# Windowed attention over 32 images: V written to DRAM twice with a skew, and TensorE's program without its loop

### What does this kernel compute?

```
x: 32 x 256 x 56 x 56 f32;  WS = 7, HEADS = 4, DH = 64
xn = group_norm(x, 32 groups)
qk = einsum('bchw,oc->bohw', xn, qk_w)          # 512 outputs: 256 for q, 256 for k
v  = relu(einsum('bchw,oc->bohw', xn, v_w))     # 256 outputs
close   windows: the 8 x 8 blocks of 7 x 7 neighbouring pixels
dilated windows: the 8 x 8 sets of 7 x 7 pixels that lie 8 apart in rows and columns
for both kinds, per window and head (49 tokens of 64 channels):
    o = softmax(q k^T * DH**-0.5) v
out = x + o_close + o_dilated
```

### What does the change do?

V's DRAM image becomes one array, `v_wide`, in which pixels stand with a skew. Every row of V is written twice, the second copy shifted, with runs of 4 (or 3) windows x 128 channels in one piece (2 KB, or 1.5 KB) where it was 512 B before. In this layout a dilated block's 49 tokens lie at one constant step, so `gather` reads straight from `v_wide`; `move`, `v_dil` and their semaphore go, and the gathers of a unit are issued in its fourth step, behind its scatters. So that four neighbouring windows lie together, the close windows of a row are kept with the left four on the even places and the right four on the odd ones; ScalarE's normalisation, GpSimd's `low`, the scores' `tokens` and VectorE's `add` follow this order. The transfers of the residual are issued two steps later. TensorE's program is written out for all images; the other engines keep their loops.

```diff
+SKEW = 17
+Y_STEP = WS * SKEW
+B_STEP = NW * SKEW - 1
+WIDE = Y_STEP * (SIDE - 1) + B_STEP * (2 * WS - 1) + NW
...
-    v_close = nc.dram_tensor("v_close", (2, PIX * P), F32).ap()
-    v_dil = nc.dram_tensor("v_dil", (2, NW * DILATED * P), F32).ap()
+    v_wide = nc.dram_tensor("v_wide", (2, WIDE * P), F32).ap()
...
         def tokens(qk, dil, row, w, h):
             a = (qd if dil else qc)[DH * h:DH * h + DH, qk, row, :]
+            w = w if dil else NW // 2 * (w % 2) + w // 2
...
         def slotted(a, offset):
-            return view(a, offset, [[SLOT, NW], [1, TOK]])
+            return view(a, offset, [[SLOT, 2], [2 * SLOT, NW // 2], [1, TOK]])
...
-            return view(a, SIDE * WS * row + WS * odd, [[2 * WS, SIDE], [1, WS]])
+            return view(a, SIDE * WS * row + SIDE // 2 * odd, [[SIDE, 2 * WS], [1, SIDE // 2]])
...
         def scatter(at, e):
                 unit, r = projected(e)
                 reached(s_vout, at.proj(e))
-                reached(s_out[r % 4], at.unit(unit, 64, 32 * (r // 4)))
-                for odd in range(2):
-                    a = view(v_close[unit % 2:unit % 2 + 1, :], odd * GROUP * P + r * TOK * P, [])
-                    o = bass.AP(a.tensor, a.offset, [[P, TOK], [2 * GROUP * P, NW // 2], [1, P]])
-                    i = vc[SLOT * odd:SLOT * odd + TOK, r, :, :]
-                    sp.dma_start(o, i).then_inc(s_out[r % 4], 16)
+                reached(s_out[r % 4], at.unit(unit, 128, 64 * (r // 4)))
+                if r == 0:
+                    for s in s_in:
+                        reached(s, at.unit(unit - 2, 32, 32))
+                for side in range(2):
+                    for again in range(2):
+                        lo = 1 if again and not side else 0
+                        n = P * (NW // 2 - lo)
+                        a = v_wide[unit % 2:unit % 2 + 1, :]
+                        at_f = Y_STEP * WS * r + NW // 2 * side + lo + again * (WS * B_STEP - 1)
+                        o = bass.AP(a.tensor, a.offset + P * at_f, [[P * Y_STEP, WS], [P * B_STEP, WS], [1, n]])
+                        i = vc[SLOT * side:SLOT * side + TOK, r, lo:, :]
+                        sp.dma_start(o, i).then_inc(s_out[r % 4], 16)
...
-            def move(at, unit):
...
         def gather(at, e):
                 unit, dil, rows = attended(e)
+                for s in s_out:
+                    reached(s, at.unit(unit, 128, 128))
                 for rr in range(2):
                     slot = rows[rr]
                     for odd in range(2):
-                        b = v_dil[unit:unit + 1, :]
-                        i = bass.AP(b.tensor, b.offset + P * (odd * DILATED + WS * rows[rr]),
-                                    [[P * NW, TOK], [2 * DILATED * P, NW // 2], [1, P]])
+                        a = v_wide[unit:unit + 1, :]
+                        i = bass.AP(a.tensor, a.offset + P * (Y_STEP * rows[rr] + B_STEP * odd),
+                                    [[P * (B_STEP + 1), TOK], [2 * B_STEP * P, NW // 2], [1, P]])
                         o = vd[SLOT * odd:SLOT * odd + TOK, slot, :, :]
                         sp.dma_start(o, i).then_inc(s_in[slot], 16)
...
                 if e % HALF == 3 and at.attends(e):
-                    move(at, e // HALF)
-                if e % HALF == 4 and at.attends(e):
-                    reached(s_move, at.unit(e // HALF, 16 * MOVES, 16 * MOVES))
-                    reached(s_mix, at.row(e - 5, 1))
+                    reached(s_mix, at.row(e - 4, 1))
                     for j in range(HALF // 2):
-                        gather(at, e + j)
+                        gather(at, e + 1 + j)
-                if e == 2 and at.attends(-1):
+                if e == 4 and at.attends(-1):
                     residual_out(at, -1, at.it - 1, 1)
...
-            with pe.Fori(1, images - 1) as it:
+            for it in range(1, images - 1):
                 for e in range(STEPS):
                     step(At(it), e)
```

More of the change, by code:

```diff
@@ L64 @@
 CHUNKS = 2 * NW
-MOVES = 14
-DILATED = WS * (SIDE - 1) + NW * (WS - 1) + 1
+SKEW = 17
+Y_STEP = WS * SKEW
+B_STEP = NW * SKEW - 1
+WIDE = Y_STEP * (SIDE - 1) + B_STEP * (2 * WS - 1) + NW
 ZEROS = 4
@@ L157, in window_attention @@
         s_in = [sem(f"s_in{n}") for n in range(NW)]
-        s_move = sem("s_move")
         s_res = [sem(f"s_res{t}") for t in range(TILES)]
@@ L263, in slotted, with by_half @@
         def slotted(a, offset):
-            return view(a, offset, [[SLOT, NW], [1, TOK]])
+            return view(a, offset, [[SLOT, 2], [2 * SLOT, NW // 2], [1, TOK]])
+        def by_half(a):
+            return view(a, 0, [[GROUP // 2, 2], [TOK, NW // 2], [1, TOK]])
         def in_rows(bank, dil, rr, wp):
@@ L270, in in_rows, with mixed @@
             return view(bank, WS * (SIDE // 2) * rr + WS * wp, [[SIDE // 2, WS], [1, WS]])
[L272 to L276, removed]
+        def mixed(bank):
+            return view(bank, 0, [[SIDE // 2, 2 * WS], [1, SIDE // 2]])
         def residual(hp, dil, row, odd):
@@ L367, in step @@
                 if e % HALF == 3 and at.attends(e):
-                    move(at, e // HALF)
-                if e % HALF == 4 and at.attends(e):
-                    reached(s_move, at.unit(e // HALF, 16 * MOVES, 16 * MOVES))
-                    reached(s_mix, at.row(e - 5, 1))
+                    reached(s_mix, at.row(e - 4, 1))
                     for j in range(HALF // 2):
-                        gather(at, e + j)
-                if e == 2 and at.attends(-1):
+                        gather(at, e + 1 + j)
+                if e == 4 and at.attends(-1):
                     residual_out(at, -1, at.it - 1, 1)
-                if e == 4 and at.attends(-1):
+                if e == 6 and at.attends(-1):
                     residual_in(at, 0, at.it, 1)
-                if e == 10:
+                if e == 12:
                     residual_out(at, 7, at.it, 0)
-                if e == 12 and at.projects(STEPS - 1):
+                if e == 14 and at.projects(STEPS - 1):
                     residual_in(at, 1, at.it + 1, 0)
@@ L583, in x_part @@
                 need(act, s_v, at.proj(r + 3))
-                nc.scalar.activation(view(xn_hi[:, t, :], r * XROW, [[SLOT, NW], [WS, WS], [1, WS]]), blocks(t, r), ACT.Identity,
-                                     bias=norm[:, 1, t:t + 1], scale=norm[:, 0, t:t + 1]).then_inc(s_xhi, 1)
+                i = view(xin[:, t, :], GROUP * r, [[SIDE // 2, 2], [WS, NW // 2], [SIDE, WS], [1, WS]])
+                o = view(xn_hi[:, t, :], r * XROW, [[SLOT, 2], [2 * SLOT, NW // 2], [WS, WS], [1, WS]])
+                nc.scalar.activation(o, i, ACT.Identity, bias=norm[:, 1, t:t + 1], scale=norm[:, 0, t:t + 1]).then_inc(s_xhi, 1)
             def turned(at, e, rr):
@@ L638, in v_part @@
                 need(dve, s_mix, at.row(HALF * before + r // 2, r % 2))
-                need(dve, s_out[r % 4], at.unit(before, 64, 32 * (r // 4) + 32))
+                need(dve, s_out[r % 4], at.unit(before, 128, 64 * (r // 4) + 64))
                 dve.wait_ge(s_v, at.proj(e))
@@ L698, in add @@
                     acc = residual(hp, dil, rows[0], odd)
-                    f = V.scalar_tensor_tensor(acc, mixed(ps_o[:, odd, :], dil), v_scale, acc, ALU.mult, ALU.add)
+                    f = V.scalar_tensor_tensor(acc, mixed(ps_o[:, odd, :]), v_scale, acc, ALU.mult, ALU.add)
                 f.then_inc(s_add, 1)
@@ L783, in low @@
                 pool.wait_ge(s_xhi, at.chunk(1, k))
-                G.tensor_tensor(out=slotted(xn_lo[:, t, :], r * XROW), in0=by_window(xt[:, k % XT_BUFFERS, :]),
+                G.tensor_tensor(out=slotted(xn_lo[:, t, :], r * XROW), in0=by_half(xt[:, k % XT_BUFFERS, :]),
                                 in1=slotted(xn_hi[:, t, :], r * XROW), op=ALU.subtract).then_inc(s_xlo, 1)
```

### What does the profiler show before the change?

How to read it: one execution, slowest core, us unless ns; L and a number is a source line. 1 busy time by engine, 2 the same in 40 slices (tenths; PEclk the granted TensorE clock), 3 DMA queues, 4 the chain that set the end, 5 groups by cost and what they waited for, 6 DMA issues and landing times.

```text
span 4115.2 us, 209833 instructions
## 1 busy us (share of the span) xinstructions
PE 3593.6 (87%) x88192; PEld 2849.4 (69%) x88192; DVE 2783.5 (68%) x4344; ACT 2039.0 (50%) x3585; POOL 2075.4 (50%) x2887
## 2 busy tenths in 40 slices
PE   5989888898888988888988889888899888898887
PEld 4767667677676766767766767667677676776776
DVE  5767666676676766767766667666677666676666
ACT  4555444554445554455544455444555445554453
POOL 3545545455454554555544545545455455554553
PEclk9999989898899999999999999989999998998998
DMA  4554444544445454455454554544545445544454
GB/s 132 163 166 150 156 138 156 169 147 157 140 158 164 153 162 153 141 159 171 151 158 140 165 166 146 155 145 154 169 150 165 149 144 160 161 157 154 137 172 130
DMA packets 725066, 634.44 MB, mean 154 GB/s; under 512 B 37424, under 2 KB 707504, under 8 KB 707760
## 3 DMA queue, kind: packets, MB, share of 16 engines
q1 hardware_dynamic: 723312, 619.72, 47.8%
q10 hardware_dynamic: 832, 0.92, 0.1%
HBM read 414.97 MB, written 308.28 MB: 176 GB/s over the span
## 4 chain that ended last, share of the span: by engine, by line
PE 42%; SPq 20%; DMA 17%; issue 11%; DVE 5%; POOL 3%; ACT 2%; POOLq 0%; DVEq 0%; ACTq 0%
SPq L335 17%; PE ps_j L416 8%; PE ps_o L506 8%; PE ps_j L417 7%; PE ps_j L418 7%; PE ps_t L486 6%; DMA vd<-v_dil 6%; DMA v_dil<-v_close 6%; PE ps_s L474 5%; DMA v_close<-vc 5%; POOL qd L811 2%; SPq L347 1%; DVE res L699 1%; DVE sums L684 1%; POOL pr L790 1%
## 5 line engine op out<-in xcount | busy, mean ns | idle before, releaser
L790 POOL TENSOR_TENSOR pr<-ex,rsum 128x784 f32<-128x784 f32 x512 | 770.3, 1504 | 1791.6 <-DVE rsum L689 1709.6
L551 ACT ACTIVATE qc<-ps_j 128x392 f32<-128x392 f32 x1024 | 521.9, 510 | 923.5 <-PE ps_j L418 912.8
L699 DVE SCALAR_TENSOR_TENSOR res<-ps_o,inv_w,res 128x392 f32<-128x392 f32 x1024 | 593.2, 621 | 449.8 <-PE ps_o L506 437.6
L551 ACT ACTIVATE pt<-ps_t 128x392 f32<-128x392 f32 x1024 | 506.9, 495 | 780.1 <-PE ps_t L486 780.1
L811 POOL COPY qd<-qc 128x392 f32<-128x392 f32 (+6 forms) x1792 | 830.8, 589 | 0.0
L416 PE MATMUL ps_j<-xn_hi,w_hi 128*128 128x392 f16 x2048 | 730.0, 356 | 19.8 <-POOL xn_lo L784 18.4
L641 DVE TENSOR_SCALAR vc<-ps_j 128x512 f32<-128x512 f32 x512 | 353.8, 691 | 581.0 <-PE ps_j L418 577.6
L416 PE MATMUL ps_j<-w_hi,xn_hi 128*128 128x128 f16 x4096 | 730.7, 222 | 6.7 <-ACT qc L551 6.7
L417 PE MATMUL ps_j<-w_lo,xn_hi 128*128 128x128 f16 x4096 | 729.3, 222 | 0.0
L418 PE MATMUL ps_j<-w_hi,xn_lo 128*128 128x128 f16 x4096 | 727.9, 222 | 0.0
L417 PE MATMUL ps_j<-xn_lo,w_hi 128*128 128x392 f16 x2048 | 720.2, 352 | 0.0
(11 more groups left out here) (47 smaller groups left out, 4418.3 us busy)
## 6 DMA issues: line engine op xcount, KB each, us to landing
xin<-x_dram SPq DMA_DIRECT2D x527, 196.0 KB, 4.4
res<-x_dram SPq DMA_DIRECT2D x64, 1568.0 KB, 8.1
v_close<-vc SPq DMA_DIRECT2D x1024, 98.0 KB
vd<-v_dil SPq DMA_DIRECT2D x1024, 98.0 KB
out_dram<-res SPq DMA_DIRECT2D x64, 1568.0 KB, 6.9
v_dil<-v_close SPq DMA_DIRECT2D x128, 196.0 KB
v_dil<-v_close SPq DMA_DIRECT2D x128, 168.0 KB
v_dil<-v_close SPq DMA_DIRECT2D x128, 140.0 KB
```

Of the source, the lines that this page charges most:

```text
L551: return nc.scalar.activation(o, i, ACT.Copy)
L699: f = V.scalar_tensor_tensor(acc, mixed(ps_o[:, odd, :], dil), v_scale, acc, ALU.mult, ALU.add)
L790: G.tensor_tensor(out=view(pr[:, e % 2, :, :], 0, [[SLOT, 2 * NW], [1, TOK]]), in0=by_window(ex[:, e % E_BUFFERS, :]), in1=rsum[:, e % 2, ...
```

### How long did it take before?

| what | before |
|---|---|
| time, median of three runs | 4092.21 us |
| profiled execution: its own time, span | 4117.03 us, 4115.2 us |
| TensorE matmul (PE), busy | 3593.6 us (87%) |
| VectorE (DVE), busy | 2783.5 us (68%) |
| GpSimd (POOL), busy | 2075.4 us (50%) |
| ScalarE (ACT), busy | 2039.0 us (50%) |
| mean granted TensorE clock | 0.921 of full |
| DMA packets, bytes | 725066, 634.44 MB |
| instruction queues (q8, q14) | 12.48 MB, 1.31 MB |
| chain that ended last, by engine | PE 42%, SyncE's queue 20%, DMA 17%, issue 11% |

### Faster or slower?

Faster: a run takes 12.5% less time than it did.

The kernel after takes 3567.11 us, the median of four runs (3560.34 to 3572.81), against 4079.52 us for the kernel before (4060.77 to 4093.78): a ratio of 0.8746 with a 95% interval of 0.8698 to 0.8794 (a fourth run of the kernel before moves its median from 4092.21 us). The profiled execution after took 3560.34 us with a span of 3558.5 us; the profiled one of before was some 37 us above its median, so the two traces differ by 556.7 us and the medians by 512 us.

What follows compares the result with a forecast made beforehand. TensorE was taken as the bound: 233.0 + 193.4 us of idle time and about 280 us of clock, 706 us, would give 3386 us. With 65 us left for new waits: 3450 us, 3380 to 3640 in 8 of 10 cases.

Steps and rivals of the forecast that it cites:

- TensorE is the bound and the next engine is far enough off: Between its waits TensorE is busy 21.00 of 21.00 us at full clock; VectorE, the next, 17.69 us.
- The waits for the dilated V go, because the gathers start some 13 us earlier once nothing is moved inside DRAM: At each unit's first mixes with vd: 233.0 us of stops go if gathers start early enough, against a 4 us wait.
- The strongest way to the other side: Slow long-stride DRAM accesses land gathers some 7 us later in each of 64 units: about 4270 us; slower 0.03.
- The loop's restart goes: At the scores where TensorE's loop starts its next pass: the third stop, 193.4 us of issue, goes without the loop.
- three stops at the start of each pass: Issue at the scores, 193.4 us in 87 stops, counted as three for each of 30 passes of TensorE's loop.
- Straight code is nothing new, since the instruction queue carries as many bytes: TensorE's written-out code must be fetched, but the queue already carries about as many bytes as the instructions executed.
- The sum: TensorE's idle time and lost clock, 706 us in all, would give 3386 us; 65 us left over makes 3450 us.
- 426 us of idle time: TensorE's stops at the first mixes with vd, 233.0 us, and at the scores, 193.4 us, forecast to go.
- 280 us of clock: Half clock behind TensorE's stops: 9 us an image times 31 images, about 280 us forecast to go.
- 65 us left for new waits: Allowance for short fetch stops and for waits that a shorter step shows on other engines: 65 us.
- That 9 us: Half clock behind TensorE's three stops in an image: about 3 us more lost behind each, 9 us an image.
- Each stop was taken by itself: TensorE's stops at the mixes, 233.0 us, and scores, 193.4 us, added as separate gains, each with its clock loss.

### Why was the prediction right, and where its sum was off?

The main cause: TensorE bounds this kernel, and the change takes away both places at which it stood still, 233.0 us of waits for the dilated V (none are left) and 193.4 us before the scores, most of it at the loop's restart (40.8 us are left). Its idle time fell from 521.6 to 179.2 us. Behind such stops the granted clock stood at 1.2 GHz, so with fewer of them its busy time for the same 88192 matmuls fell too, from 3593.6 to 3379.3 us: some 650 us of the span were at the lower clock before and some 78 us after.

*TensorE is the bound and the next engine is far enough off*: right. It is now busy for 95% of the span, and VectorE for 78% with the same busy time as before.

*The waits for the dilated V go, because the gathers start some 13 us earlier once nothing is moved inside DRAM*: right. They fell from 233.0 us to nothing. Counted from the moment at which TensorE is ready for the first mix, the gathers start 14.5 us ahead in place of 0.4 us (medians of 64 units), so some 14 us earlier. With the gathers alone issued three steps later and no move in the kernel, it took 4192.23 us (a single run). The strongest way to the other side, reads at long strides that land late, did not come: no gather was waited for.

*The loop's restart goes*: right. Issue before the scores fell from 193.4 to 40.8 us, and with TensorE's loop alone written out the kernel took 3865.47 us, 5.6% less than before. The trace before holds the loop's branch: 29 jumps back took 4.1 to 6.2 us each, 142.5 us in all, and the one that leaves the loop 0.08 us. The Trainium skill, "Runtime: NRT & Kernel Launch", section "Instruction fetch mechanics", says that branching breaks the sequential prefetch of code; the trace before agrees, since each jump back lies in a stop, the longest of 5.4 us, and the branch not taken in none. The forecast counted three stops at the start of each pass; two of them stand there (168 us), the third half an image later (23 us).

*Straight code is nothing new, since the instruction queue carries as many bytes*: this step failed. The bytes are indeed alike (12.48 and 11.47 MB), but what counts is when they arrive. The kernel after stops 125.4 us for issue, and of its 98 stops above 0.2 us away from the ends 97 end 1.15 to 1.70 us behind a packet of the instruction queue, where some 10% would by chance. Most of them stand just behind the residual's 1.6 MB transfers: with its loads left out, issue fell to 54.0 us and the time to 3479.54 us; with a further copy inside DRAM that nothing waits for, issue rose to 241.6 us and the time to 3736.59 us. The same section of the Trainium skill calls the cost of crossing a 16 KiB block of code mostly hidden; by count the trace agrees, with 97 of 700 such packets waited for, but these cost 109 us or 3% of the span.

*The sum*: 426 us of idle time and 280 us of clock were forecast to go, 706 us, less 65 us left for new waits, so 641 us. In the two traces 556.7 us went, 85 us less. Of these, 19 are idle time (361 us forecast with the 65 taken off, 342.4 measured): the 65 us were too few for the code that now comes late. The other 66 are the clock (280 us forecast from three windows of one image, 214.3 measured over the span), and this was the term that was most off. The lower clock cost about 250 us before, 7.8 us an image and not 9, and about 33 us are left, since some of the new stops are followed by it as well. That 9 us was so near is luck: the forecast takes idle times of 3.1, 4.1 and 5.9 us from 6, 6 and 7 us, which gives 2.9, 1.9 and 1.1 us, 6 us an image; and a mean of 0.72 over 12 us says that 6.7 us were at half clock, not that they were lost. The rest of the 117 us between the forecast and the measured time, some 32 us, is in the two profiled executions: the one before was 25 us above the time that the forecast started from, the one after 7 us below its median.

*Each stop was taken by itself*: this held for the whole change and not for its parts. The loop alone written out gave 5.6%, the layout alone 3.7% (3948.61 us), both together 12.5%. With the layout alone, the waits for the dilated V went, but rows of issue grew from 228.9 to 358.5 us: the kernel waited for code instead. Why they grew was not separated, so this part of the account stays open.

*A part that was not needed*: with the residual's transfers back at their old steps the kernel took 3549.56 us, 0.8666 of before, so moving them brought nothing that shows.

### What carries over to other kernels?

The wait on a chain of transfers was decided here by when its last link was issued: find the instruction that waits, and count back from it through the queue that issues. Where TensorE is the bound and its program is long, its code is one more stream beside the data: stops labelled issue that follow packets of the instruction queue say so, and large transfers that nobody waits for can still cost time there (169 us for 103 MB here). Two stops on one engine need not add up: taking away the one can lengthen the other, so try both before the smaller gain of either is believed.

### What did the runs show of the hardware that was not expected?

A jump back of TensorE's loop took 4.1 to 6.2 us, the branch that was not taken 0.08 us (kernel before, 29 and 1).

The stops for code lie behind the bursts. Four windows of the kernel after (us, busy us per engine, granted clock, DMA share, GB/s):

```profile
2066.00:2070.00 4.00, 4.00 (x103) 3.51 (x101) 2.83 (x5) 3.23 (x7) 1.50 (x1) 1.00 0.97 339
2070.00:2074.00 4.00, 3.75 (x80) 2.53 (x80) 3.14 (x5) 2.61 (x4) 1.82 (x2) 1.00 0.67 218
...
2078.00:2082.00 4.00, 4.00 (x96) 3.45 (x96) 3.44 (x6) 2.79 (x7) 3.74 (x7) 1.00 0.93 335
2082.00:2086.00 4.00, 3.35 (x115) 2.43 (x114) 2.66 (x4) 1.79 (x4) 4.00 (x7) 1.00 0.77 248
```

While the DMA engines are full, at 0.97 and 0.93, TensorE is busy throughout; it stops 0.25 and 0.65 us in the windows behind them. These two stops cost no clock, which stayed at 1.00.

Fewer and larger packets bought little on the DMA engines. The main queue went from 723312 packets to 416880 with 2% fewer bytes (619.72 to 606.86 MB), and the time that its packets took only from 47.8% of 4115.2 us to 51.7% of 3558.5 us, that is from 1967 to 1840 us of all engines, 6% less. And a write of 49 pieces of 2 KB took 0.746 us to issue, where one of 196 pieces of 512 B took 0.351 us: the number of pieces does not set the time of an issue here. The two differ in their address patterns as well (7 x 7 pieces at two long strides, against 49 x 4), and what of it costs the time was not tried.
